# A graph-attention and attention layer pair on eight cores: second half of the transposed probabilities moved to another engine, with new step orders

## What was changed

The copy of the second half of the transposed probabilities (`p3t_out1`) goes from VectorE to ScalarE. The four `spread_a` steps stand at places 0, 2, 4 and 6 of TensorE's list, between the first feature products, where they stood at 0 to 3. The products of ones ahead of the first feature product go from 5 to 3, and the one ahead of the second is gone. All engines have new orders, and the tiles new banks. Core of the diff:

```diff
-        ("spread_a", (0, 1, 2, 3)),
-        ("features0", (4, 5, 6, 7, 15, 17, 36, 37)),
-        ("features1", (8, 9, 10, 11, 22, 23, 25, 41)),
-        ("features2", (12, 13, 18, 19, 21, 33, 34, 35)),
-        ("scores1", (14, 16, 20, 26, 28, 38, 39, 49)),
-        ("transpose_p1", (24, 27, 40, 46, 58, 59, 73, 86)),
-        ("values1a", (29, 31, 42, 51, 64, 67, 76, 88)),
-        ("values1b", (30, 32, 43, 53, 65, 68, 78, 92)),
+        ("spread_a", (0, 2, 4, 6)),
+        ("features0", (1, 3, 5, 8, 23, 24, 25, 44)),
+        ("features1", (7, 9, 10, 11, 22, 36, 41, 42)),
+        ("features2", (12, 13, 15, 17, 19, 20, 21, 35)),
+        ("scores1", (14, 16, 18, 26, 27, 37, 38, 43)),
+        ("transpose_p1", (28, 29, 34, 47, 66, 67, 69, 79)),
+        ("values1a", (30, 32, 39, 51, 71, 77, 82, 84)),
+        ("values1b", (31, 33, 40, 53, 74, 80, 83, 88)),
...
     "scalar": [
-        ("exp1", (23, 24, 41, 50, 53, 54, 71, 76)),
-        ("attn_hi", (27, 30, 31)),
+        ("exp1", (24, 25, 28, 48, 54, 61, 66, 87)),
+        ("attn_hi", (29, 32, 33)),
...
-        ("exp3a", (131, 139, 146, 155, 163, 170, 174, 179)),
-        ("exp3b", (132, 140, 148, 157, 164, 171, 176, 180)),
-        ("spread_r3", (135, 142, 151, 159, 167, 172, 178, 183)),
-        ("rb_out", (138, 144, 154, 162, 169, 177, 182, 185)),
-        ("p3t_out0", (145, 149, 153, 165, 173, 175, 181, 184)),
+        ("exp3a", (131, 142, 148, 158, 166, 172, 183, 185)),
+        ("exp3b", (132, 143, 149, 159, 167, 173, 179, 186)),
+        ("spread_r3", (134, 145, 152, 161, 169, 175, 184, 188)),
+        ("rb_out", (137, 150, 155, 164, 171, 180, 189, 193)),
+        ("p3t_out0", (141, 146, 156, 176, 177, 181, 187, 191)),
+        ("p3t_out1", (147, 151, 157, 174, 178, 182, 190, 192)),
...
     "vector": [
-        ("scores1", (13, 16, 21, 26, 28, 38, 49, 63)),
-        ("max1", (17, 20, 30, 39, 42, 43, 62, 67)),
-        ("normalise1", (22, 24, 35, 44, 47, 48, 71, 72)),
-        ("fold_out", (25, 27, 34, 37)),
+        ("scores1", (13, 15, 17, 28, 29, 37, 46, 71)),
+        ("max1", (18, 21, 24, 34, 38, 50, 51, 76)),
+        ("normalise1", (23, 25, 30, 42, 44, 57, 61, 78)),
+        ("fold_out", (26, 27, 36, 40)),
...
-        ("p3t_out1", (177, 185, 194, 227, 246, 247, 261, 266)),
...
 BANKS = {
-    "s1": (2, 4, 1, 1, 6, 2, 0, 3),
-    "h0": (4, 2, 3, 4, 1, 4, 4, 5),
-    "h1": (7, 1, 1, 7, 3, 6, 1, 4),
+    "s1": (2, 4, 3, 3, 6, 4, 2, 0),
+    "h0": (0, 3, 1, 1, 7, 6, 3, 1),
+    "h1": (2, 6, 7, 4, 1, 2, 7, 2),
...
 FILL = {
     ("spread_a", 0): 8,
-    ("features0", 0): 5,
-    ("features0", 1): 1,
+    ("features0", 0): 3,
 }
...
-            def p3t_out0(g):
-                act.wait_ge(s_p3tmm, 2 * g + 1)
+            def p3t_out(g, half):
+                act.wait_ge(s_p3tmm, 2 * g + half + 1)
                 if g < 2:
 
                     act.wait_ge(s_foldout, 4)
                 wait(act, s_atmm, g - R_P3T + 1)
-                activation(p3t[g % R_P3T][:, 0:4, :], split_tile("p3t0", g, 4), ACT.Copy).then_inc(bank_of("p3t0", g), 1)
+                activation(p3t[g % R_P3T][:, 4 * half:4 * half + 4, :], split_tile(f"p3t{half}", g, 4),
+                           ACT.Copy).then_inc(bank_of(f"p3t{half}", g), 1)
...
-            def p3t_out1(g):
-                dve.wait_ge(s_p3tmm, 2 * g + 2)
-                wait(dve, s_atmm, g - R_P3T + 1)
-                V.tensor_copy(p3t[g % R_P3T][:, 4:8, :], split_tile("p3t1", g, 4)).then_inc(bank_of("p3t1", g), 1)
```

More of the change, by code:

```diff
@@ L11 @@
     "tensor": [
-        ("spread_a", (0, 1, 2, 3)),
[7 rows of a table removed]
-        ("features_out_a", (44, 47, 54, 63, 74, 87, 89, 105)),
-        ("features_out_b", (45, 48, 55, 66, 79, 95, 99, 107)),
[3 rows of a table removed]
[L25 to L30, removed]
[6 rows of a table removed]
@@ L37 @@
-        ("out_projection", (152, 153, 161, 177, 181, 185, 190, 191)),
+        ("spread_a", (0, 2, 4, 6)),
[7 rows of a table added]
+        ("features_out_a", (45, 48, 54, 57, 75, 89, 96, 105)),
+        ("features_out_b", (46, 49, 55, 61, 87, 90, 106, 108)),
[3 rows of a table added]
+        ("transpose_gat", (64, 70, 73, 86, 103, 107, 126, 127)),
+        ("ffn_up", (72, 93, 114, 130)),
+        ("ffn_down", (76, 85, 98, 100, 118, 122, 134, 137)),
+        ("transpose_x1", (92, 95, 112, 113, 138, 139, 150, 155)),
+        ("queries", (102, 121, 148, 158)),
@@ L38 @@
+        ("keys", (110, 125, 149, 159)),
[6 rows of a table added]
+        ("out_projection", (153, 157, 163, 174, 178, 183, 190, 191)),
     ],
     "scalar": [
-        ("x_hi", (0, 2, 4, 5, 12, 17, 19, 22)),
+        ("x_hi", (0, 2, 4, 5, 13, 17, 19, 21)),
         ("w_heads_hi", (1, 7, 9)),
[4 rows of a table removed]
-        ("attn_hi", (27, 30, 31)),
[5 rows of a table removed]
[L52 to L60, removed]
[3 rows of a table removed]
-        ("rb_out", (138, 144, 154, 162, 169, 177, 182, 185)),
-        ("p3t_out0", (145, 149, 153, 165, 173, 175, 181, 184)),
[4 rows of a table added]
+        ("attn_hi", (29, 32, 33)),
[5 rows of a table added]
+        ("wo_out", (58, 60, 68, 74, 104, 108, 120, 122)),
+        ("exp2", (64, 69, 73, 89, 111, 113, 124, 127)),
@@ new lines @@
+        ("p2t_out", (70, 71, 77, 92, 114, 116, 129, 130)),
+        ("exp_gat", (72, 75, 80, 98, 115, 119, 135, 136)),
+        ("gt_out", (76, 81, 85, 102, 118, 121, 139, 140)),
+        ("hidden_out", (84, 110, 128, 144)),
+        ("x1t_hi_out", (109, 112, 125, 126, 153, 154, 162, 165)),
+        ("q_out", (117, 133, 160, 168)),
+        ("k_out", (123, 138, 163, 170)),
[3 rows of a table added]
+        ("rb_out", (137, 150, 155, 164, 171, 180, 189, 193)),
+        ("p3t_out0", (141, 146, 156, 176, 177, 181, 187, 191)),
@@ L66 @@
+        ("p3t_out1", (147, 151, 157, 174, 178, 182, 190, 192)),
     ],
     "vector": [
-        ("x_lo", (0, 3, 5, 6, 10, 12, 14, 19)),
+        ("x_lo", (0, 3, 5, 6, 10, 12, 14, 20)),
         ("split_a", (1,)),
@@ L72 @@
         ("masks", (11,)),
[4 rows of a table removed]
-        ("fold_out", (25, 27, 34, 37)),
-        ("elu1a", (29, 32, 45, 58, 74, 76, 82, 101)),
-        ("elu1b", (31, 36, 50, 59, 75, 80, 83, 110)),
-        ("late_masks", (46,)),
[16 rows of a table removed]
-        ("v_out", (147, 149, 170, 182, 220, 241, 242, 248)),
[4 rows of a table removed]
-        ("at_norm", (183, 198, 222, 240, 249, 257, 268, 270)),
[4 rows of a table removed]
-        ("final_norm", (225, 236, 237, 258, 267, 275, 282, 283)),
[4 rows of a table added]
+        ("fold_out", (26, 27, 36, 40)),
+        ("elu1a", (31, 39, 43, 60, 75, 85, 91, 101)),
+        ("elu1b", (33, 41, 47, 62, 82, 87, 94, 104)),
+        ("late_masks", (45,)),
[19 rows of a table added]
+        ("v_out", (177, 192, 193, 196, 228, 233, 245, 255)),
+        ("at_norm", (190, 210, 214, 240, 243, 253, 263, 265)),
[4 rows of a table added]
+        ("final_norm", (222, 226, 237, 251, 259, 264, 274, 275)),
     ],
@@ L112 @@
         ("attn_lo", (2, 3, 4)),
-        ("x_beta", (5, 6, 9, 13, 17, 25, 29, 31)),
[5 rows of a table removed]
+        ("x_beta", (5, 8, 10, 13, 22, 26, 34, 35)),
[5 rows of a table added]
     ],
@@ L123 @@
     "a": (0, 1, 2, 3),
[10 rows of a table removed]
-    "gat": (7, 5, 5, 7, 1, 2, 2, 7),
[13 rows of a table removed]
-    "hid": (2, 7, 6, 1),
-    "k": (0, 3, 6, 0),
-    "q": (4, 2, 2, 4),
[10 rows of a table added]
+    "gat": (1, 2, 6, 4, 3, 2, 1, 3),
[13 rows of a table added]
+    "hid": (5, 6, 1, 1),
+    "k": (5, 2, 0, 4),
+    "q": (6, 0, 1, 2),
 }
@@ L836, in _ @@
                 "hidden_out": hidden_out, "x1t_hi_out": x1t_hi_out, "k_out": k_out, "q_out": q_out,
-                "exp3a": lambda g: exp3(g, 0), "exp3b": lambda g: exp3(g, 1), "p3t_out0": p3t_out0, "spread_r3": spread_r3,
+                "exp3a": lambda g: exp3(g, 0), "exp3b": lambda g: exp3(g, 1), "p3t_out0": lambda g: p3t_out(g, 0),
+                "p3t_out1": lambda g: p3t_out(g, 1), "spread_r3": spread_r3,
                 "rb_out": rb_out,
@@ L1107, in _ @@
                 "x1t_lo_out": x1t_lo_out, "v_out": v_out, "max3a": lambda g: max3(g, 0), "max3b": lambda g: max3(g, 1),
-                "recip3": recip3, "p3t_out1": p3t_out1, "at_norm": at_norm, "y3_add": y3_add,
+                "recip3": recip3, "at_norm": at_norm, "y3_add": y3_add,
                 "stats2": lambda g: bn_stats(2, g, y3[g % R_Y3], read_out("y3", g)),
```

## The program it belongs to

```python
def _gat_heads(x, adj, W, a):
    Wh = jnp.einsum('bnf,hfo->bhno', x, W)
    f1 = jnp.einsum('bhno,ho->bhn', Wh, a[:, :O])
    f2 = jnp.einsum('bhno,ho->bhn', Wh, a[:, O:])
    e = f1[:, :, :, None] + f2[:, :, None, :]
    e = jnp.where(e > 0, e, LEAKY_ALPHA * e)
    e = jnp.where(adj[None, None] > 0, e, NEG_INF)
    return jnp.einsum('bhnm,bhmo->bhno', jax.nn.softmax(e, axis=-1), Wh)

def _L0_gnn_ref(enc_inputs, adj, ...):
    h = jax.nn.elu(_gat_heads(enc_inputs, adj, W_heads, a_heads))
    h = jnp.transpose(h, (0, 2, 1, 3)).reshape(B, N, -1)
    out = jax.nn.elu(_gat_heads(h, adj, W_out[None], a_out[None])[:, 0])
    ffn = jnp.maximum(out @ w1 + b1, 0.0) @ w2 + b2
    return layernorm(ffn + out) * ln_gamma + ln_beta

def _L1_gnn_ref(h, adj, ...):
    q, k, v = (split_heads(h @ W.T + b) for W, b in ((Wq, bq), (Wk, bk), (Wv, bv)))
    scores = jnp.einsum('bhqd,bhkd->bhqk', q, k) * scale
    attn = jax.nn.softmax(jnp.where(adj == 0, -jnp.inf, scores), axis=-1)
    return merge_heads(jnp.einsum('bhqk,bhkd->bhqd', attn, v)) @ Wo.T + bo

x = layernorm(x + _L0_gnn_ref(x, adj, ...))
x = layernorm(x + _L1_gnn_ref(x, adj, ...))
```

## Where the time went without the edit

| what | value |
| --- | --- |
| time of the profiled execution | 169.8 us |
| its span on the slowest core (core 6) | 168.1 us |
| PE busy | 156.3 us (93%) |
| DVE busy | 129.1 us (77%) |
| ACT busy | 109.2 us (65%) |
| POOL busy | 38.5 us (23%) |
| PE busy in 0 to 10, 10 to 20, 20 to 30, 30 to 40 us | 7.62, 10.00, 10.00, 7.73 us |
| PE, DVE busy in 40 to 60 us | 19.46, 18.99 us of 20 |
| PE busy in 60 to 150 us | 89.90 us of 90 |
| PE, DVE, ACT busy in 150 to 160 us | 9.61, 8.53, 8.07 us |
| PE busy in 160 to 168.1 us | 2.02 us |
| POOL busy in 30 to 40 us | 5.83 us |
| chain that ended last | PE 79%, DVE 11% |
| fold_out product (L925), mean of 16 | 651 ns |

### One profiled run, no edit

How to read it: one execution, slowest core, us unless ns; L and a number is a source line. 1 busy time by engine, 2 the same in 40 slices (tenths; PEclk the granted TensorE clock), 3 DMA queues, 4 the chain that set the end, 5 groups by cost and what they waited for, 6 DMA issues and landing times.

```text
span 168.1 us, 4521 instructions; the slowest of 8 cores (164.1 to 168.1 us)
## 1 busy us (share of the span) xinstructions
PE 156.3 (93%) x1154; PEld 133.2 (79%) x1154; DVE 129.1 (77%) x393; ACT 109.2 (65%) x376; POOL 38.5 (23%) x57
## 2 busy tenths in 40 slices
PE   5899999959899999999999999999999999999950
PEld 2558999948888989999898889789887979877630
DVE  1447679999998979861889698738989897778872
ACT  3308548983769779977545434699594949977800
POOL 0003400580000000050145244243434251001122
PEclk9999999999999999999999999999999999999998
DMA  4799999100000000000000000000000001100012
GB/s 63 216 292 275 213 280 226 82 0 4 0 2 2 0 4 0 0 4 2 2 0 0 4 0 2 6 2 0 4 2 0 4 0 39 62 4 0 31 44 87
DMA packets 5128, 8.22 MB, mean 49 GB/s; under 512 B 432, under 2 KB 3824, under 8 KB 4976
## 3 DMA queue, kind: packets, MB, share of 16 engines
q1 hardware_dynamic: 5024, 7.87, 17.4%
q10 hardware_dynamic: 80, 0.07, 0.1%
HBM read 6.89 MB, written 1.05 MB: 47 GB/s over the span
## 4 chain that ended last, share of the span: by engine, by line
PE 79%; DVE 11%; issue 5%; DMA 2%; POOLq 0%; DVEq 0%; ACT 0%; ACTq 0%
PE psum L519 17%; PE psum L507 7%; PE psum L626 5%; PE psum L554 4%; PE psum L563 4%; PE psum L654 4%; DVE p3t_all L925 4%; PE psum L614 3%; PE psum L646 3%; PE psum L538 3%; PE psum L582 2%; DVE e L937 2%; PE psum L584 2%; PE psum L583 2%; PE psum L608 2%
## 5 line engine op out<-in xcount | busy, mean ns | idle before, releaser
L519 PE MATMUL psum<-wout,em_all 128*128 128x258 f32 x128 | 30.0, 380 | 0.0
L519 PEld LDWEIGHTS psum<-wout,em_all 128*128 128x128 f32 x128 | 23.5, 190 | 3.0
L804 ACT ACTIVATE e_all<-psum,nb 128x128 f32<-128x128 f32 x64 | 22.6, 382 | 3.5 <-DVE nb L1057 3.2
L1149 POOL TENSOR_TENSOR rstd<-ve,neg_half 128x1 f32<-128x1 f32 x24 | 13.4, 565 | 43.7 <-DVE ve L1005 43.7
L507 PE MATMUL psum<-p1t,wh 128*128 128x128 f32 x128 | 16.1, 276 | 2.0 <-DVE e L937 2.0
L507 PEld LDWEIGHTS psum<-p1t,wh 128*128 128x128 f32 x128 | 15.4, 192 | 2.7 <-issue 2.5
L695 ACT ACTIVATE wh<-psum 128x344 f32<-128x344 f32 x24 | 10.5, 451 | 10.7 <-PE psum L466 4.9
L1139 POOL TENSOR_TENSOR gat<-gat,bias 128x256 f32<-128x256 f32 x8 | 5.8, 731 | 48.7 <-PE psum L538 48.7
L962 DVE SCALAR_TENSOR_TENSOR em_all<-em_all,psum 128x512 f32<-128x512 f32 x16 | 10.8, 681 | 5.3 <-ACT em_all L725 5.3
L804 ACT ACTIVATION_READ_ACCUMULATOR e_all<-psum,nb 128x1 f32 x64 | 14.3, 223 | 0.0
L702 ACT ACTIVATE e<-e,nm 128x128 f32<-128x128 f32 x32 | 12.4, 396 | 1.9 <-DVE nm L949 1.9
(11 more groups left out here) (130 smaller groups left out, 402.9 us busy)
## 6 DMA issues: line engine op xcount, KB each, us to landing
wout<-w_out SPq DMA_DIRECT2D x1, 1024.0 KB, 11.1
xn<-x SPq DMA_DIRECT2D x1, 1024.0 KB, 18.1
out<-fin SPq DMA_DIRECT2D x8, 128.0 KB, 1.7
ffn_w<-w_ffn SPq DMA_DIRECT2D x1, 768.0 KB, 14.8
em_all<-w_chunk SPq DMA_DIRECT2D x2, 344.0 KB, 6.6
xt<-x_t SPq DMA_DIRECT2D x1, 512.0 KB, 8.0
gt<-w_attn SPq DMA_DIRECT2D x2, 256.0 KB, 12.2
row<-rows SPq DMA_DIRECT2D x1, 384.0 KB, 16.2
```

Of the source, the lines that this page charges most:

```text
L519: last = mm(dst, em[g % R_EM][:, t, :], wout[:, t, :], start=(t == 0), stop=(t == HT - 1))
L804: last = activation(e3[g % R_E3][:, i, :], tile(f"sc{r}", g)[:, t * N:(t + 1) * N], ACT.Exp, bias=nb3[g][:, i:i + 1], accum_out=sum3[g][:, ...
L1149: P.tensor_tensor(rstd[i][g][:, :], ve[i][g][:, :], neg_half[:, :], ALU.pow).then_inc(s_rstd[i], 1)
```

## A guess before measuring

TensorE, busy 89.90 of 90 us from 60 to 150 us, was taken to set the end. The sum was 168.99 - 1.0 + 0.2, about 168.2 us, likeliest 168.1, range 166.5 to 169.6 us.

## Measured

The kernel now needs 0.92% more time.

| kernel | median us | lowest to highest | runs |
| --- | --- | --- | --- |
| before | 168.98 | 168.07 to 169.27 | 18 |
| the change | 170.94 | 169.47 to 174.43 | 18 |

The ratio is 1.0092, with a 95% interval of 1.0075 to 1.0110: the change made the kernel slower by 0.9%.

A forecast was written before the change was run, and what follows sets the result against it.

The forecast's parts named there:

- TensorE sets the end, and only its idle time can be won: From 60 to 150 us TensorE is busy 89.90 of 90 us; only idle time or unneeded work elsewhere can be won.
- Between 60 and 150 us the move is off the path: Moving the copy takes 5.5 us from VectorE, puts about 4.9 us on ScalarE; off the path from 60 to 150 us.
- The start: Three fewer fills save about 1.3 us, later spreads up to 0.7; TensorE reaches 16 us of its list 1.3 to 2 sooner.
- Most of it does not last: At 37.62 us TensorE had waited 1.98 us for VectorE's fourth-graph scores; VectorE should arrive there near the old time.
- The 1.0 us that the forecast kept up to 60 us: Gain kept up to 60 us from the earlier start, with 0.5 us of TensorE's idle left in 40 to 60 us.
- The end: After the last exponentials four copies follow one another on ScalarE where two did; charged 0.2 us.
- The rival: Both fold_out quarters beside GpSimd at 1.5 us a product: TensorE waits 2 us longer at 38 us; 169.7 us; slower 0.25.

## Afterwards

### Why the prediction was wrong

**The main cause.** The forecast was 168.1 us; the kernel went from 168.98 to 170.94 us. It got slower because in the new orders TensorE, which sets the end, waits where it did not wait before. From the first attention scores to the last output projection it took 139.4 us before and 141.5 us in the change, on cores with no low clock; up to the end of a core's span that is 145.8 to 146.1 us against 147.7 to 148.0 on seven of eight cores. In 60 to 150 us TensorE's idle time went from 0.23 to 1.80 us. With the moved copy cut to 4 of 128 columns the change still needed 141.3 us, and the kernel before with its copy cut as far 139.3, so 1.9 us of the 2.15 us belong to the new orders with their banks, and 0.25 us to the copy. The slowest of the eight cores, which gives the time, shows only part of this: the ratio was 1.0092 (1.0075 to 1.0110), 1.0041 on a second chip, and with the copy cut 169.66 us against 169.25 on a third. It also holds the start: before, the cores of one execution ended between 164.1 and 168.1 us as their first scores started between 18.3 and 21.9 us, and in the change all but one started by 20.6 us.

The steps of the prediction:

- *TensorE sets the end, and only its idle time can be won.* Right for the kernel before: TensorE made 79% of the chain, and 80% after. It cut the other way too: where TensorE has no idle time, a new order can win none and can add some, and the forecast priced only the first.
- *Between 60 and 150 us the move is off the path, so that part costs nothing.* **This is the step that failed**, not for the copy but for all that came with it. The forecast took that part over unchanged and asked only what the copy adds there. But every engine had a new order, and a part that is full under one order need not be full under another. New waits stood at 81 us (0.30 us, for VectorE), 124 us (0.85, VectorE) and 135 us (0.39, ScalarE), together 1.54 us, and the idle time of that part grew by 1.57 us. They are not single slips: with the one at 124 us taken away, one of 0.79 us stood 1.4 us later, and with all three taken away the part from the first scores to the last output projection took 141.78 us instead of 141.55, though the waits left at 76 to 150 us summed to 0.96 us and not 1.58.
- *The start: 16 us of the old list reached 1.3 to 2 us sooner.* Mis-sized, because it was read from one core, the slowest, on which TensorE ran at half rate up to 13 us. There the four spreads took 2.05 us and the five fills 2.32; on a core at full rate from 5.3 us they took 1.20 and 1.25. On cores at full rate the fills partly filled a wait: with fewer of them TensorE waited 1.32 us for the DMA of a weight chunk at 8.4 us on one core, and 1.2 us on another. Over the eight cores the first scores started at 18.3 to 21.9 us before and at 18.5 to 20.6 after, but for one core at 24.2. With the new start alone the kernel took 169.37 us against 169.44, ratio 0.9989 (0.9973 to 1.0005), where the forecast had 1.0 us.
- *Most of it does not last: TensorE waits again for VectorE's scores of the fourth graph.* Right in kind. TensorE waited 0.60 and 1.64 us around there in the change, and 1.46 + 0.52 + 0.44 or 1.98 + 0.34 + 0.44 us before, on two cores. The 1.0 us that the forecast kept up to 60 us did not come, as the kernel with the new start alone shows.
- *The end: 0.2 us for four copies in a row on ScalarE.* About right for this change: the wait for them was 0.29 us, and cutting the copy took 0.25 us off the part from the first scores to the last output projection. It was not right for the copy by itself: moved alone, under the old orders, it made that part 1.8 us longer, all behind 145 us, where ScalarE went from 9.12 to 11.27 us busy in 15 us (171.85 us against 169.31, ratio 1.0228, 1.0078 to 1.0378). How the new orders avoid this is an inference. They leave more of TensorE's work for the end: 88 value, transpose and output-projection products behind the last query or key product, where 70 stood. That stretch became 2.4 us longer with the same 0.4 us of idle time, while the stretch from the first scores up to it, with that work gone, became only 0.3 us shorter, since 1.3 us more of idle time stand in it.
- *The rival: the products that fold the second layer's weights run beside GpSimd at 1.5 us each, and TensorE waits some 2 us longer for the scores behind them.* Two of the eight ran so on most cores, as three did before on the core with 145.8 us. So the wait did not grow, and the slower side came by a way that the forecast had not named. But the price of such a product was real: on one core only one ran so, the wait of 1.64 us was missing, and the part from the first scores to the end took 146.7 us instead of 147.7 to 148.0.

Two other reasons are out: the clock, since in an execution with no low stretch on any core the part from the first scores to the end was still 147.7 to 148.2 us on all eight; and the start, by the run with it alone.

What stays open: which steps of VectorE's and ScalarE's lists make them late. The new orders with the copy back on VectorE were tried at one set of places and took 174.08 us (median of 4, 172.49 to 174.35), with 1.3 us of wait for those copies themselves, so the places are part of that time. The new orders with a well placed copy on VectorE, and the banks apart from the orders, weren't tried. So "the new orders" means the orders and the banks together.

### What to carry to other kernels

When the engine that sets the end is full for 90 us, a new order of the same work can win no idle time there and can add some: before any gain elsewhere is counted, go through each new place of its steps and ask who must have delivered by then, and give "it stays full" a price. A wait in a trace marks where the lack of another engine shows; moving the step that it waits for handed the wait on here (0.85 us at 124 us became 0.79 us at 126 us, for another engine). And read a start over all cores: a fill that is time lost on the slowest core may be hidden behind a DMA on the others.

### What the runs showed of the hardware

**TensorE's rate at the start differs by core and execution.** Timeline of PE in the change, core 5 and then core 2 (start, duration):

```profile
6.13 1.46 PE L436 MATMUL psum<-ones 128*128 128x512 bf16 x3
7.85 2.63 PE L447 MATMUL psum<-em_all,xt 128*128 128x344 f32 x4 [0.26 <-DMA em_all<-w_chunk]
10.42 0.79 PE L475 MATMUL psum<-a_pick 64*128 64x256 f32 x2
...
15.90 0.79 PE L475 MATMUL psum<-a_pick 64*128 64x256 f32 x2
```

```profile
6.23 0.82 PE L436 MATMUL psum<-ones 128*128 128x512 bf16 x3
8.38 1.40 PE L447 MATMUL psum<-em_all,xt 128*128 128x344 f32 x4 [1.32 <-DMA em_all<-w_chunk]
9.70 0.50 PE L475 MATMUL psum<-a_pick 64*128 64x256 f32 x2
```

The same instructions take 1.46 and 0.82, 2.63 and 1.40, 0.79 and 0.50 us. Core 5 ran at half rate (the 1.2 GHz level) until 16 to 18 us although TensorE was busy for 10.95 of the 11.20 us before 16.6; the others had risen by 5.4 to 7.6 us. Its first scores started at 24.2 us, those of the others at 18.5 to 20.6 us. The granted clock in the windows reads 1.00 for both, so at the start the durations must be read, not that column. The Trainium skill ("TensorE: Matmul & The Clock Gate", section "Part 1: The HAM clock gate") calls half rate the default that activity releases, and the number of slow products at the start "run-variable". The traces agree: the first eight products of ones took 446 ns each (3.57 us for 8), five at the full rate 250 ns each (1.25 us for 5), and when the rate rose varied from core to core, from 4.6 to 17.9 us.

**Stretches of a mean granted clock of 0.81.** On one chip all cores had 8 to 15 us of it from some 15 to 18 us on, and in some kernels pairs of cores (4 and 5, 6 and 7) had further ones at the same moments as each other. Windows of core 4 (the clock is the third value from the end), first of the kernel before with the new start alone, then of the change with the old start, where shorter stretches stand in each window:

```profile
17.00:32.00 15.00, 15.00 (x95) 14.82 (x94) 11.77 (x34) 9.95 (x33) 2.24 (x2) 0.81 0.67 197
...
50.00:60.00 10.00, 10.00 (x53) 8.81 (x52) 7.44 (x23) 5.01 (x17) 0.00 (x0) 0.86 0.01 2
85.00:95.00 10.00, 10.00 (x49) 8.56 (x49) 6.87 (x21) 5.35 (x15) 2.67 (x5) 0.90 0.01 2
```

TensorE is busy without a gap in these windows. In the change with the old start this core took 150.1 us from the first scores to the end, and cores without the later stretches 147.5 to 147.8. On that chip the change was slower by more (ratios 1.015 and 1.017 for its variants) than where they are missing (1.004). Whether the new orders bring more of them was not shown: with the new start alone the same core had two later ones, of 3.3 and 3.9 us, and with the new orders and the old start three, of 5 to 7.5 us.

**VectorE beside GpSimd.** Timeline of VectorE and then of GpSimd in the change, core 2:

```profile
32.18 0.42 DVE L926 SCALAR_TENSOR_TENSOR p3t_all<-wout,row 128x256 f32<-128x256 f32 x1
...
32.53 1.48 DVE L926 SCALAR_TENSOR_TENSOR p3t_all<-wout,row 128x256 f32<-128x256 f32 x1
...
33.95 1.48 DVE L926 SCALAR_TENSOR_TENSOR p3t_all<-wout,row 128x256 f32<-128x256 f32 x1
```

```profile
32.24 1.49 POOL L1121 TENSOR_TENSOR wk_lo<-gt,wk_hi 128x512 fp32r<-128x512 f32 x1 [15.94 <-ACT wk_hi L688]
33.76 1.38 POOL L1121 TENSOR_TENSOR wq_lo<-gt,wq_hi 128x512 fp32r<-128x512 f32 x1
```

The same product of two SBUF tiles takes 0.42 us alone and 1.48 us while GpSimd subtracts SBUF tiles, about as long as one of its subtractions. The product that began at 32.18 us, just before the first subtraction, still took 0.42. The Trainium skill ("GPSIMD Engine Reference", section "8. Key points") states that GpSimd shares its SBUF interfaces with VectorE, with contention for VectorE instructions that have two SBUF inputs. The trace agrees with its 0.42 and 1.48 us.
